# A two-layer mixture of gated MLPs: the first splits and transfers in another order, and every h buffer at one alignment

### What is the reference?

```
# layer 0: one expert per batch, hidden width 256
e = argmax(cond[b])
x = x + (silu(x @ Wup[e] + bup) * (x @ Wgate[e] + bgate)) @ Wdown[e] + bdown
# layer 1: two experts weighted by a softmax of the scores, and a shared MLP, hidden width 512
w1, w2 = top-2 softmax weights, normalized
x = x + sum over (w1, expert 1), (w2, expert 2), (1, shared) of
        w * (gelu_tanh(x @ gate) * (x @ up)) @ down
```

### What does the change do?

SyncE loads the first W0 in one transfer instead of two, and the second and third piece of the shared weights in one instead of two, ahead of the first expert's. The second shared piece is rounded by VectorE, ahead of the first residual; the third by ScalarE, with its rest on GpSimd; both pieces of the first expert's gate and up are rounded by ScalarE. The rest of x for batch 2 moves from GpSimd to VectorE. The rounding of W0 for batch 2 comes before those of expert 2, and the halved bias of batch 2 no longer waits for `x1_done`. Two of the 16 dummy matmuls at the start are left out. Last, the first pair of the h ring moves from ahead of the 192-byte pad to behind it, where the other two lie.

```diff
+SHARED_LOADS = ((0, DOWN1 // 2), (DOWN1 // 2, W1))
...
-WARM = 16
+WARM = 14
...
-        h_hi0, h_lo0 = sb("h1_hi0", [P, HALF * S], F32R), sb("h1_lo0", [P, HALF * S], F32R)
         sb("before_moving", [P, MOVING_PAD])
...
-        h_hi1, h_lo1, h_hi2, h_lo2 = [sb(f"h1_{what}{r}", [P, HALF * S], F32R) for r in (1, 2) for what in ("hi", "lo")]
-        h_hi, h_lo = [h_hi0, h_hi1, h_hi2], [h_lo0, h_lo1, h_lo2]
+        h_hi = [sb(f"h1_hi{r}", [P, HALF * S], F32R) for r in range(H_RING)]
+        h_lo = [sb(f"h1_lo{r}", [P, HALF * S], F32R) for r in range(H_RING)]
...
# SyncE
-                if b:
-                    sp.dma_start(raw[:, :], w).then_inc(w0_loaded[b % W0_RING], 16)
-                    return None
-
-                sp.dma_start(raw[:, 0:DOWN0], w[:, 0:DOWN0]).then_inc(w0_loaded[b], 16)
-                return raw[:, DOWN0:W0], w[:, DOWN0:W0]
+                sp.dma_start(raw[:, :], w).then_inc(w0_loaded[b % W0_RING], 16)
...
-            down_to, down_from = load0(0)
+            load0(0)
             load0(1)
-            sp.dma_start(down_to, down_from).then_inc(down0_loaded, 16)
             load_shared(1)
             load1(0, 1)
-            load_shared(2)
             load_x(1)
...
# GpSimd
-                pool.wait_ge(x1_done, b)
+                if b > AHEAD:
+                    pool.wait_ge(x1_done, b)
                 nc.gpsimd.tensor_scalar(half_bup0[:, :], raw0(b)[:, BIAS0:BIAS0 + C0], 0.5, None,
...
             rest_shared(0)
-            pool.wait_ge(x1_lo_done, 1)
+            pool.wait_ge(shared_split[1], 1)
             rest_w1_first(0)
+            rest_shared(2)
             rest_w1_first(1)
-            rest_x(AHEAD)
             halve_bias(AHEAD)
             rest_w0(AHEAD, 0)
-            rest_w1(2, 0, 2, 0)
-            rest_w1(1, 1, 1, 0)
+            rest_w1(2, 0, 1, 0)
+            rest_w1(1, 1, 2, 0)
...
# ScalarE
                     if first and s == 0:
+                        round_x(AHEAD)
                         round_w0(AHEAD, 0)
-                        round_w1(0, 0, 2, 0, first=True)
...
                     if first and s == 1:
+                        round_w1(0, 0, 2, 0, first=True)
+                        round_w1(0, 0, 1, 1, first=True)
+                    elif first and s == 2:
                         round_w1(0, 0, 2, 1, first=True)
...
+            def round_w1_first(n):
+                lo, hi = W1_FIRST[n]
+                act.wait_ge(w1_loaded[1][0], 16)
+                nc.scalar.copy(w1_hi[1][:, lo:hi], w1_raw[1][0][:, lo:hi]).then_inc(w1_hi_first[n], 1)
...
             silu(0)
             silu(1)
-            round_shared(1)
             nc.scalar.activation(table_out[:, 1:2], table_in[:, :], ACT.Gelu_apprx_tanh)
+            round_w1_first(0)
+            round_shared(2)
             gelu(0, 0)
-            lo, hi = W1_FIRST[1]
-            act.wait_ge(w1_loaded[1][0], 16)
-            nc.scalar.copy(w1_hi[1][:, lo:hi], w1_raw[1][0][:, lo:hi]).then_inc(w1_hi_first[1], 1)
-            round_x(AHEAD)
-            round_w1(0, 0, 1, 1, first=True)
+            round_w1_first(1)
             layer1(0, 0, first=True)
...
# VectorE
+            def rest_x(b):
+                dve.wait_ge(x_hi_done, b - AHEAD + 1)
+                nc.vector.tensor_tensor(row(x_lo, b), row(x, b), row(x_hi, b).bitcast(F32),
+                                        ALU.subtract).then_inc(x_first_lo, 1)
...
+                    if first and s == 0:
+                        rest_x(AHEAD)
...
             product0(0)
+            round_shared(1)
             residual0(0)
             round_x1(0)
             rest_x1(0)
             rest_shared(1)
             product0(1)
-            lo, hi = W1_FIRST[0]
-            dve.wait_ge(w1_loaded[1][0], 16)
-            nc.vector.tensor_copy(w1_hi[1][:, lo:hi], w1_raw[1][0][:, lo:hi]).then_inc(w1_hi_first[0], 1)
-            round_shared(2)
             product(0, 0, 0)
-            rest_shared(2)
...
# TensorE
-                pe.wait_ge(x_lo_done, b - AHEAD + 1)
+                if b == AHEAD:
+                    pe.wait_ge(x_first_lo, 1)
+                else:
+                    pe.wait_ge(x_lo_done, b - AHEAD)
                 pe.wait_ge(x1_done, b)
```

More of the change, by code:

```diff
@@ L181, in program @@
         w0_loaded = [sem(f"w0_loaded{j}") for j in range(W0_RING)]
-        down0_loaded = sem("down0_loaded")
-        shared_loaded = [sem(f"shared_loaded{n}") for n in range(len(SHARED_PIECES))]
+        shared_loaded = [sem(f"shared_loaded{n}") for n in range(len(SHARED_LOADS))]
         w1_loaded = [[sem(f"w1_loaded{k}_{j}") for j in range(2)] if k else None for k in range(MLPS)]
@@ L190, in program @@
         x_hi_done = sem("x_hi_done")
+        x_first_lo = sem("x_first_lo")
         x_lo_done = sem("x_lo_done")
@@ L244, in load_shared @@
             def load_shared(n):
-                lo, hi = SHARED_PIECES[n]
+                lo, hi = SHARED_LOADS[n]
                 sp.dma_start(w1_raw[0][0][:, lo:hi], shared_packed[:, lo:hi]).then_inc(shared_loaded[n], 16)
@@ L495, in layer1 @@
                         round_x(b + AHEAD + 1)
+            def round_w1_first(n):
+                lo, hi = W1_FIRST[n]
+                act.wait_ge(w1_loaded[1][0], 16)
+                nc.scalar.copy(w1_hi[1][:, lo:hi], w1_raw[1][0][:, lo:hi]).then_inc(w1_hi_first[n], 1)
             def round_shared(n):
                 lo, hi = SHARED_PIECES[n]
-                act.wait_ge(shared_loaded[n], 16)
+                act.wait_ge(shared_loaded[1 if n else 0], 16)
                 nc.scalar.copy(w1_hi[0][:, lo:hi], w1_raw[0][0][:, lo:hi]).then_inc(shared_hi_done[n], 1)
@@ L549, in round_shared @@
                 lo, hi = SHARED_PIECES[n]
-                dve.wait_ge(shared_loaded[n], 16)
+                dve.wait_ge(shared_loaded[1], 16)
                 nc.vector.tensor_copy(w1_hi[0][:, lo:hi], w1_raw[0][0][:, lo:hi]).then_inc(shared_hi_done[n], 1)
@@ L732, in down0_first @@
             def down0_first(b):
-                if b == 0:
-                    pe.wait_ge(down0_loaded, 16)
                 for c in range(C0):
```

### Where does the old version spend its time?

One profiled execution on the slowest core, in us unless ns is written; L12 is line 12 of the kernel. 1 busy time (PEld: TensorE's weight loads), 2 busy tenths in 40 slices (PEclk: granted clock), 3 DMA queues, 4 the chain that ended last, 5 costly groups with the idle time before them and its releaser, 6 DMA issues.

```text
span 132.0 us, 2837 instructions
## 1 busy us (share of the span) xinstructions
PE 123.5 (94%) x1012; PEld 120.3 (91%) x1012; DVE 90.9 (69%) x177; ACT 99.7 (76%) x185; POOL 86.4 (65%) x75
## 2 busy tenths in 40 slices
PE   5999975797999999999999999999999999999991
PEld 4788964796999999999999999999999999999990
DVE  3468846059863996489765995399748977658591
ACT  3459785596877997799859987799769964986660
POOL 0210826999968798669956995879954982497000
DMA  2799997058359303950187006700383010001001
GB/s 78 216 324 271 405 422 289 0 182 271 148 191 324 128 0 53 366 222 0 25 310 297 9 0 219 282 22 0 76 286 160 5 42 2 0 0 42 2 0 40
DMA packets 5790, 18.85 MB, mean 143 GB/s; under 512 B 784, under 2 KB 1936, under 8 KB 5776
## 3 DMA queue, kind: packets, MB, share of 16 engines
q1 hardware_dynamic: 5632, 18.41, 40.3%
q10 hardware_dynamic: 144, 0.26, 0.7%
HBM read 17.62 MB, written 1.05 MB: 141 GB/s over the span
## 4 chain that ended last, share of the span: by engine, by line
PE 74%; DMA 7%; POOL 6%; SPq 4%; DVE 3%; issue 2%; ACT 1%; DVEq 0%; POOLq 0%
PE up_ps L697 9%; PE up_ps L701 9%; PE up_ps L698 9%; PE gate_ps L697 8%; PE gate_ps L698 8%; PE gate_ps L701 8%; PE out_ps L697 8%; PE out_ps L701 8%; PE out_ps L698 8%; DMA w_raw<-w 6%; POOL w_lo L328 4%; POOL w_lo L316 1%; SPq L259 1%; DMA route_sb<-cond 1%; DVE h_lo L638 1%
## 5 line engine op out<-in xcount | busy, mean ns | idle before, releaser
L328 POOL TENSOR_TENSOR w_lo<-w_raw,w_hi 128x512 fp32r<-128x512 f32 (+1 forms) x31 | 56.2, 1837 | 10.9 <-ACT w_hi L424 10.5
L627 DVE SCALAR_TENSOR_TENSOR up_ps<-gelu_h,mix,up_ps 128x512 f32<-128x512 f32 x31 | 23.4, 754 | 28.4 <-PE up_ps L701 25.6
L453 ACT ACTIVATE gelu_h<-gate_ps 128x512 f32<-128x512 f32 (+1 forms) x49 | 28.8, 589 | 12.4 <-PE gate_ps L701 11.8
L638 DVE TENSOR_TENSOR h_lo<-up_ps,h_hi 128x512 fp32r<-128x512 f32 x47 | 32.1, 684 | 0.1
L697 PE MATMUL up_ps<-x_hi,w_hi 128*128 128x256 f32 x107 | 29.7, 277 | 1.0 <-POOL w_lo L316 1.0
L697 PE MATMUL gate_ps<-x_hi,w_hi 128*128 128x256 f32 x107 | 29.9, 279 | 0.7 <-POOL w_lo L328 0.7
L698 PE MATMUL gate_ps<-x_hi,w_lo 128*128 128x256 f32 x107 | 29.7, 278 | 0.0
L701 PE MATMUL gate_ps<-x_lo,w_hi 128*128 128x256 f32 x107 | 29.6, 277 | 0.0
L701 PE MATMUL up_ps<-x_lo,w_hi 128*128 128x256 f32 x107 | 29.6, 277 | 0.0
L698 PE MATMUL up_ps<-x_hi,w_lo 128*128 128x256 f32 x107 | 29.6, 276 | 0.0
L697 PE MATMUL out_ps<-h_hi,w_hi 128*128 128x256 f32 x96 | 27.0, 281 | 2.3 <-DVE h_lo L638 2.3
(11 more groups left out here) (94 smaller groups left out, 180.3 us busy)
## 6 DMA issues: line engine op xcount, KB each, us to landing
w_raw<-w SPq DMA_DIRECT2D x16, 768.0 KB, 5.5
w_raw<-w SPq DMA_DIRECT2D x7, 386.5 KB, 5.8
out_t<-x SPq DMA_DIRECT2D x8, 128.0 KB, 4.7
w_raw<-shared SPq DMA_DIRECT2D x3, 256.0 KB, 4.1
x<-x_t SPq DMA_DIRECT2D x1, 512.0 KB, 8.3
w_raw<-w SPq DMA_DIRECT2D x1, 258.5 KB, 2.9
x<-x_t ACTq DMA_DIRECT2D x1, 256.0 KB, 3.6
x<-x_t SPq DMA_DIRECT2D x1, 256.0 KB, 6.8
```

Of the source, the lines that this page charges most:

```text
L328: nc.gpsimd.tensor_tensor(w1_lo[k][:, lo:hi], w1_raw[k][odd][:, lo:hi], w1_hi[k][:, lo:hi].bitcast(F32), ALU.subtract).then_inc(w1_split[k ...
L453: nc.scalar.activation(gelu_h[s % H_RING][:, cols], gate1_ps[s % GATE_RING][:, cols], ACT.Gelu_apprx_tanh).then_inc(gelu_done, 1)
L627: ins = nc.vector.scalar_tensor_tensor(h_at(s, parts)[:, cols], gelu_h[r][:, cols], mix[:, bass.ds(b * TOP_K + k - 1, 1)], up, ALU.mult, A ...
L638: nc.vector.tensor_tensor(h_lo[r][:, cols], h_at(s, parts)[:, cols], h_hi[r][:, cols].bitcast(F32), ALU.subtract).then_inc(h_lo_done, 1)
```

### How fast was the old version?

| | |
|---|---|
| time, median of 3 runs | 133.82 us (133.62 to 134.61) |
| the profiled execution's own time | 133.76 us |
| its span in the trace | 132.0 us |
| granted TensorE clock | 1.00 throughout |
| busy over the span: PE, ACT, DVE, POOL | 123.5, 99.7, 90.9, 86.4 us |
| PE busy of 12.00 us, from 0 to 12 us | 10.34 us |
| PE busy of 20.00 us, from 12 to 32 us | 15.95 us (4.00 + 3.01 + 2.61 + 3.31 + 3.02) |
| PE busy of each 15.00 us, from 45 to 120 us | 15.00 us |
| share of the DMA engines, 12 to 20 us | 0.96, then 1.01 |

### What was expected?

TensorE, without idle time from about 32 us, was taken to pass on what the start gains: 2.3 less 0.3 gives 2.0 us, plus 0.5 for the h pair, together 2.5: 131.3 us, range 129.9 to 133.0.

### What happened to the run time?

Faster: a run takes 3.1% less time than it did.

| | before | after |
|---|---|---|
| time, median of the runs compared | 133.89 us (133.62 to 134.61) | 129.82 us (129.78 to 130.09) |
| runs compared | all four | 130.09, 129.78, 129.82 us |
| ratio | | 0.9693 (95% interval 0.9644 to 0.9743) |
| profiled execution, its span | 133.76, 132.0 us | 130.09, 128.2 us |
| PE busy of the 20.00 us from 12 to 32 us | 15.95 us | 18.94 us |

A forecast was written before the change was run, and what follows sets the result against it.

The forecast's parts named there:

- 2.0 us of start: Start, up to expert 2's gate matmul at 24.70 us: 2.3 us earlier, less 0.3 us for the larger W0 transfer.
- the moved h pair: Down matmuls reading the first h buffer: 0.02 to 0.04 us saved per step, two steps in eight batches, taken as 0.5 us.
- The main cause: Start: the halved bias waits for an unrelated VectorE residual, GpSimd idles 3.58 us, TensorE waits 1.03 and 0.69 us for GpSimd.
- From about 32 us on TensorE has no idle time: TensorE after the start: what it gains or loses before about 32 us moves the end one for one.
- GpSimd's chain: GpSimd's start, from 13.6 us: two expert splits 3.02, shared piece about 1.3, bias 0.21, W0's split 1.27; ends 19.4, not 22.3.
- expert 2's gate split: On GpSimd, once ScalarE has rounded that weight: estimated at 19.9 us against 22.3, 2.3 us earlier for the row at 24.70.
- The 0.3 us taken off for the larger first transfer: Start: the first matmuls wait for 386.5 KB of W0 instead of 258.5 KB, a loss of 0.3 us.
- ScalarE's table load: Start, on ScalarE: the change lets the table load begin earlier; no size given.
- The way to a slower end: VectorE waits for the doubled shared transfer, ScalarE for the expert weight; first GELUs over 3 us later, near 134.5 us.

### Why the prediction had the direction right and the size too small

The prediction was 131.3 us, 2.5 us less, as 2.0 us of start and 0.5 of the moved h pair. Measured were 129.82 us and a ratio of 0.9693: 4.1 us by the medians. The main cause is the one it named: the halved bias of batch 2 waited for a residual that it doesn't need, GpSimd idled 3.58 us there, and TensorE waited behind it. With this wait dropped alone the kernel took 131.27 us against 134.01. The term that was too small is the start: 3.05 us between the traces instead of 2.0.

- "From about 32 us on TensorE has no idle time": it held. It is busy 15.00 of each 15.00 us from 45 to 120 us in both traces, so the start's gain reached the end in full.
- GpSimd's chain, predicted to reach the end of W0's split at 19.4 us: it ended at 19.2, but not term by term. It started at 13.81 us instead of 13.6, its first three splits took 3.75 us (13.81 to 17.56) instead of 4.32, and the bias 0.36 (17.56 to 17.92) instead of 0.21. That the end fits so well is in part luck.
- The step that failed is the next one, that expert 2's gate split waits until ScalarE has rounded that weight, "which I estimate at 19.9 us". ScalarE started that cast at 18.04 us, right behind the second rounding of h, was through with it after 1.07 us, and GpSimd went on without a pause at 19.19. The gate matmul came at 21.66 us instead of 24.70, 3.04 us earlier and not 2.3. (By the prediction's own numbers, 22.3 less 19.9, it would be 2.4.)
- The 0.3 us taken off for the larger first transfer: a later start came, and it counts, but it is in the 19.2 above. GpSimd's chain began 0.22 us later; the first matmul was 0.26 us later, the first of layer 1 even 1.16, and ScalarE's table load, which was to begin earlier, began at 11.65 us instead of 10.99. In the changed start such a delay is passed on in full: with only the h pair put back, whose start has the same instructions, the first down matmul of layer 0 came 0.74 us earlier (9.80 against 10.54), and so did the matmul behind the last wait (27.66 against 28.40). So of the 1.0 us that the gate gained beyond the forecast about 0.5 are the wait for ScalarE that did not come, 0.4 the shorter chain and 0.1 the smaller delay. How much of the delay the larger transfers cause isn't shown. With the transfers of before put back, and the h pair as before in both kernels, the ratio was 0.9741 (0.9702 to 0.9780) against 0.9762 (0.9729 to 0.9794): the transfers make no difference that can be seen. The Trainium skill (Perfetto Trace Analysis, section DMA Optimizations) gives both sides, that larger transfers use the memory better and that smaller ones "may allow some to start sooner"; the second fits the first matmul (6.78 us before, 7.04 after), though another trace with the smaller transfer has it at 7.75, and neither shows in the time.
- The moved h pair was put at 0.5 us; in the traces it is 0.53, from 97.23 to 96.70 us between the same two matmuls. It is 0.04 us in each step that reads the pair, two steps a batch. The times that differ in this pair alone, 129.89 to 131.08 us and 129.78 to 130.09, overlap, so it is the traces that show it. Another 0.18 us, in the four steps behind the last wait, stood in no term; their cause is open.
- The way to a slower end did not come. VectorE did wait for the doubled shared transfer, but 1.17 us, the first residual went from 10.44 to 11.60 us, and the first GELU from 12.55 to 14.09, not over 3 us later.

The prediction did not part the dropped wait from the new order, and the two cover the same waits. The new order of splits, roundings and transfers, alone, gave 1.9 us (ratio 0.9855, 0.9803 to 0.9907), the dropped wait alone 2.7, the two together 3.5. The waits of TensorE from 17 to 32 us show it: 4.05 us before, 1.17 with the wait dropped alone, 2.39 with the order alone, 0.97 with both and the h pair as before. So the dropped wait takes away 2.88, the order 1.66, and both together 3.08 and not 4.54. What is left is the wait behind the last GELU there, 1.01 us with the whole change: then ScalarE is busy 9.90 of the 10.00 us from 17 to 27, with the wait dropped alone 8.61, and there the same matmul comes without a wait. That it then stands at 28.42 us, and at 28.40 with the whole change, is chance: counted from the first down matmul of layer 0 it comes 22.08 us later before, 18.50 with the wait dropped alone and 17.86 with the whole change.

The busy time of each engine in that stretch (stretch, its length, PE, PEld, DVE, ACT, POOL, then clock, DMA share and GB/s), first the whole change, then the dropped wait alone:

```profile
17.00:27.00 10.00, 10.00 (x90) 9.95 (x88) 6.11 (x12) 9.90 (x19) 10.00 (x11) 1.00 0.71 275
```

```profile
17.00:27.00 10.00, 8.83 (x75) 8.46 (x75) 5.86 (x11) 8.61 (x18) 10.00 (x12) 1.00 0.74 290
```

The advice of the Trainium skill (Perfetto Trace Analysis, Optimization Strategies), to work on the engines that keep the matmul engine waiting, agrees: TensorE is the busiest engine (123.5 of 132.0 us before), and its waits from 17 to 32 us fell from 4.05 to 1.01 us by what the other engines do earlier.

### What carries over to other kernels?

Where an engine off the bottleneck idles in front of a tiny instruction, ask whether that instruction needs all that it waits for: here one superfluous wait on a 128x2 operation was worth 2.7 us of 134. Sum a gain at one matmul that stands behind the waits, in both traces; delays ahead of that point are in it already. And expect two remedies for one chain of waits to give less than their sum: here both took away the same waits, and ScalarE, 9.90 of 10.00 us busy, was the next bound.

### What was not expected of the hardware?

Matmuls whose moving operand is the h pair ahead of the 192-byte pad start 0.118 us apart instead of 0.113 (0.71 and 0.68 us for six), with the same clock of 1.00 and the same shapes; why the place matters was not tried. When the first transfers land differs from one execution to the next with the same transfers: the first layer-0 down matmul came between 9.37 and 9.92 us in three kernels with the old transfers and between 9.80 and 10.63 us in three with the new, and in the changed start such a difference (0.74 us between two of them) reaches the matmul behind the last wait whole.
